# First layer of a two-layer graph network: queries ahead of keys, tile by tile, and selector constants copied by ScalarE

### Which function is being tuned?

```python
xn = _layernorm(x, axis=-1)                      # x: 256 nodes x 512
# attention of layer 0, 8 heads of 64
q, k, v = jnp.split(jnp.einsum('bnd,hd->bnh', xn, w_qkv), 3, axis=-1)
q = softmax(q, axis=-1) * scale                  # over the 64 of a head
k = softmax(k, axis=-2)                          # over the nodes
context = jnp.einsum('bhnd,bhne->bhde', k, v)
# graph part of layer 0: which pairs of the 8192 edges are linked
adj = adj.at[row, col].set(1.0)
adj = adj.at[col, row].set(1.0)
h = xn @ W + b                                   # then three steps of adj @ cur
```

### What does the change do?

In the list of weights q0 stands ahead of k0. TensorE runs 22 fillers in place of 30, transposes tile 0, makes the first query tile's first chunk, transposes tile 1, and goes on with the rest of the query tile and half of the keys; the counts come in runs of 12, 16, 12, 12 and 12 in place of 20, 20 and 24, with half of the keys, or one tile of queries or values, between them. VectorE normalises tile 0 before it prepares the edges, and its key maxima and query shift move to fit. GpSimd makes pick and spread no longer, and its other constants come before the roots of the variance; ScalarE copies pick and spread from the identity, and the experts' gate product waits for them.

```diff
@@ -52,7 +52,7 @@
         with nc.sbuf_tensor("raw_r", [P, RAWS, UNIT], f32r) as raw_r:
             pass
         raw = sb("raw", [P, RAWS, UNIT])
-        ORDER = ["k0", "q0", "v0", "gnn0", "out0", "w1t", "up0", "w2t", "down0",
+        ORDER = ["q0", "k0", "v0", "gnn0", "out0", "w1t", "up0", "w2t", "down0",
                  "gat1", "k1", "q1", "v1", "out1", "gat2", "up1", "down1"]
         unit_of, units = {}, []
         for name in ORDER:
@@ -232,6 +232,7 @@
         degree_ready = sem("degree_ready")
         kinv_ready, sign_loaded = sem("kinv_ready"), sem("sign_loaded")
         xn_less_one, sum_full = sem("xn_less_one"), sem("sum_full")
+        selectors = sem("selectors")
 
         w_high, w_low = sem("w_high"), sem("w_low")
 
@@ -316,17 +317,13 @@
                     nc.gpsimd.tensor_tensor(rstd[:, t:t + 1], veps[:, t:t + 1], minus_half[:, t:t + 1], ALU.pow)\
                         .then_inc(rstd_ready, 1)
 
-            roots(0)
             then(nc.gpsimd.memset(ones[:, :], 1.0))
             then(nc.gpsimd.affine_select(out=before[:, :], in_=ones[:, :], compare_op=ALU.is_gt, fill=0.0,
                                          base=0, pattern=[[1, P]], channel_multiplier=-1))
-            then(nc.gpsimd.memset(pick[:, :, :].bitcast(f32), 0.0))
-            fill(pick[:, :, :], 0, [[-1, 2 * H], [0, P]], 1)
-            then(nc.gpsimd.memset(spread[:, :, :, :].bitcast(f32), 0.0))
-            fill(spread[:, :, :, :], 0, [[-2, 8], [-1, 2], [0, FF]], 1)
             then(nc.gpsimd.memset(headmask[:, :, :], 0.0))
             fill(headmask[0:64, :, :], 0, [[2, C], [-1, H]], 0)
             fill(headmask[64:128, :, :], 1, [[2, C], [-1, H]], 0)
+            roots(0)
             pool.wait_ge(small_in, SMALLS)
             for a in range(2):
                 then(nc.gpsimd.tensor_tensor(attblk[:, :, a * H:(a + 1) * H], headmask[:, :, :],
@@ -355,8 +352,8 @@
                     act.wait_ge(*xT_read[i])
                 copy(xT[:, :, 0:P], bank[b][:, :].rearrange("p (c n) -> p c n", c=C)).then_inc(xT_ready[0], 1)
 
-            def mix_exps(L):
-                for m in range(C):
+            def mix_exps(L, parts=range(C)):
+                for m in parts:
                     act.wait_ge(kmax_ready, 2 * L + m // 2 + 1)
                     if L:
                         act.wait_ge(yT_full, 2)
@@ -416,13 +413,20 @@
             act.wait_ge(iota_bf_ready, 1)
             nc.scalar.activation(kmax[:, 0:1], iota_bf[:, 0:1], ACT.Sign).then_inc(sign_loaded, 1)
             act.wait_ge(turn_ready, 1)
-            steps_part(0, 8)
+            steps_part(0, 4)
             xT_part(0, 0)
-            steps_part(8, 20)
-            mix_exps(0)
-            steps_part(20, 40)
+            steps_part(4, 20)
+            act.wait_ge(consts, 1)
+            one_of = ident[0:2 * H, 0:2 * H].unsqueeze(2)
+            copy(pick[:, :, :], one_of.broadcast_to([2 * H, 2 * H, P])).then_inc(selectors, 1)
+            copy(spread[:, :, :, :].rearrange("p m a f -> p (m a) f"), one_of.broadcast_to([2 * H, 2 * H, FF]))\
+                .then_inc(selectors, 1)
+            mix_exps(0, (0, 1))
+            steps_part(20, 28)
+            mix_exps(0, (2, 3))
+            steps_part(28, 48)
             mix_q(0)
-            steps_part(40, 64)
+            steps_part(48, 64)
             mix_v(0, (6, 7))
             for t in range(T):
                 act.wait_ge(ek_full, t + 1)
@@ -792,21 +796,25 @@
             dve.wait_ge(iota_ready, 1)
             V.tensor_copy(iota_bf[:, :], iota_i[:, :]).then_inc(iota_bf_ready, 1)
             go(V.tensor_copy(iota_f[:, :], iota_i[:, 0:E0]))
-            for t in range(T):
-                dve.wait_ge(x_in[t], 16)
-                variance(0, t, xa[:, t, :])
+            dve.wait_ge(x_in[0], 16)
+            variance(0, 0, xa[:, 0, :])
+            dve.wait_ge(x_in[1], 16)
+            go(V.bn_stats(stats[:, 1, :], xa[:, 1, :]))
+            norm_rows(0, xn[:, 0, :], xa[:, 0, :], 0)
+            settle()
+            go(V.bn_aggr(mv[:, 1, :], stats[:, 1, :]))
+            settle()
+            V.tensor_scalar(veps[:, 1:2], mv[:, 1, 1:2], EPS, None, ALU.add).then_inc(var_ready, 1)
             dve.wait_ge(edges_in, 32)
             go(V.tensor_copy(edges[:, :, :], edges_i[:, :, :]))
             settle()
             go(V.tensor_scalar(radix[:, :], edges[:, 0, :], float(P), None, ALU.is_ge))
             V.tensor_scalar(turn[:, :], edges[:, 1, :], -1.0, 0.5, ALU.mult, ALU.add).then_inc(turn_ready, 1)
+            norm_rows(0, xn[:, 1, :], xa[:, 1, :], 1)
             settle()
             go(V.scalar_tensor_tensor(edges[:, 0, :], radix[:, :], -float(P), edges[:, 0, :], ALU.mult, ALU.add))
             settle()
             go(V.tensor_scalar(radix[:, :], radix[:, :], -FIELD - 1.0, 1.0, ALU.mult, ALU.add))
-            for t in range(T):
-                norm_rows(0, xn[:, t, :], xa[:, t, :], t)
-            xT_part(0, 1)
             settle()
             dve.wait_ge(iota_bf_ready, 1)
 
@@ -821,12 +829,16 @@
                                               ALU.is_equal)
                     ins.then_inc(onehot_ready, 1)
 
-            onehots(0, 20)
+            onehots(0, 2)
+            xT_part(0, 1)
+            onehots(2, 20)
             dve.wait_ge(sign_loaded, 1)
-            k_max(0)
-            onehots(20, 40)
+            k_max(0, (0,))
+            onehots(20, 30)
+            k_max(0, (1,))
+            onehots(30, 48)
             q_shift(0, (0, 1))
-            onehots(40, 60)
+            onehots(48, 60)
             dve.wait_ge(b_down_in, 16)
             go(V.tensor_copy(b_down_hi[:, :], b_down1))
             settle()
@@ -1213,16 +1225,17 @@
                                                   ident[:, :])
                     ins.then_inc(xT_full, 1)
 
-            def rows_of(name, banks, full, i, tiles=range(T)):
+            def rows_of(name, banks, full, i, tiles=range(T), chunks=range(C)):
 
                 w = Weight(name)
                 for t in tiles:
                     pe.wait_ge(xT_ready[t], i + 1)
-                    for c in range(C):
+                    for c in chunks:
                         if t == 0:
                             pe.wait_ge(*arrived(w.unit(c)))
                         ins = mm(bank[banks[t]][:, :], xT_at(c, t), w.at(c), start=c == 0, stop=c == C - 1)
-                    ins.then_inc(full, 1)
+                    if C - 1 in chunks:
+                        ins.then_inc(full, 1)
 
             def k_of(name, full, i, parts=range(C)):
 
@@ -1372,11 +1385,14 @@
                     mm(half(b, 0), iota_bf[:, 0:P], iota_bf[:, :], start=True, stop=True)
 
             pe.wait_ge(iota_bf_ready, 1)
-            idle_turns(1, 30)
+            idle_turns(2, 22)
             pe.wait_ge(consts, 1)
-            xT_made(0, xn, (0, 1))
+            xT_made(0, xn, (0, 1), (0,))
             idle_turns(2, 6)
-            k_of("k0", k_full, 0)
+            rows_of("q0", (0, 1), q_full, 0, (0,), (0,))
+            xT_made(0, xn, (0, 1), (1,))
+            rows_of("q0", (0, 1), q_full, 0, (0,), (1, 2, 3))
+            k_of("k0", k_full, 0, (0, 1))
 
             def counts(j0, j1):
                 for j in range(j0, j1):
@@ -1390,11 +1406,15 @@
                 return ins
 
             assert ET // 2 * P <= int(FIELD)
-            counts(0, 20)
-            rows_of("q0", (0, 1), q_full, 0)
-            counts(20, 40)
-            rows_of("v0", (6, 7), v_full, 0)
-            counts(40, 64).then_inc(sums_full, 1)
+            counts(0, 12)
+            k_of("k0", k_full, 0, (2, 3))
+            counts(12, 28)
+            rows_of("q0", (0, 1), q_full, 0, (1,))
+            counts(28, 40)
+            rows_of("v0", (6, 7), v_full, 0, (0,))
+            counts(40, 52)
+            rows_of("v0", (6, 7), v_full, 0, (1,))
+            counts(52, 64).then_inc(sums_full, 1)
             pe.wait_ge(ekT_ready, 4)
             ek_made(0, (4, 5))
             pe.wait_ge(q_shifted, 2)
@@ -1465,6 +1485,7 @@
             up("up0", 4, 6)
             gate_rows(0, 6)
             up("up0", 6, 7)
+            pe.wait_ge(selectors, 2)
             gate_spread(0, (4, 5, 7, 6))
             up("up0", 7, 8)
             for part in (range(0, 4), range(4, 8)):
```

### What did one profiled run look like?

One profiled execution on the slowest core, in us unless ns is written; L12 is line 12 of the kernel. 1 busy time (PEld: TensorE's weight loads), 2 busy tenths in 40 slices (PEclk: granted clock), 3 DMA queues, 4 the chain that ended last, 5 costly groups with the idle time before them and its releaser, 6 DMA issues.

```text
span 212.9 us, 2978 instructions
## 1 busy us (share of the span) xinstructions
PE 204.5 (96%) x1034; PEld 145.0 (68%) x1034; DVE 151.2 (71%) x433; ACT 70.0 (33%) x162; POOL 21.1 (10%) x36
## 2 busy tenths in 40 slices
PE   6999999999999999999999999999888999999994
PEld 4786465577577999874476888789684464588741
DVE  3799999978899662169365967989973688946302
ACT  2712866234220102145021158970155302104200
POOL 3860010000111100000024000000110002110000
PEclk9999999999999999999999999999999999999999
DMA  5999799945032230019000000000009200000002
GB/s 164 336 388 390 231 419 414 407 193 190 8 108 93 61 136 0 3 53 323 18 0 3 2 0 0 3 0 0 0 5 291 101 0 0 2 3 0 0 0 99
DMA packets 8957, 23.65 MB, mean 111 GB/s; under 512 B 2408, under 2 KB 2408, under 8 KB 8944
## 3 DMA queue, kind: packets, MB, share of 16 engines
q1 hardware_dynamic: 8656, 23.42, 30.5%
q10 hardware_dynamic: 288, 0.07, 0.1%
HBM read 22.95 MB, written 0.52 MB: 110 GB/s over the span
## 4 chain that ended last, share of the span: by engine, by line
PE 81%; DVE 15%; issue 2%; POOL 0%; ACT 0%; POOLq 0%; DVEq 0%
PE bank L1224 11%; PE bank L1316 10%; PE bank L1328 10%; PE bank L1198 9%; PE bank L1273 7%; PE bank L1372 6%; PE bank L1235 3%; PE bank L1279 3%; DVE ring L817 3%; PE bank L1386 3%; PE bank L1280 2%; PE bank L1340 2%; PE bank L1212 2%; DVE ring L820 2%; PE bank L1342 2%; PE bank L1341 2%
## 5 line engine op out<-in xcount | busy, mean ns | idle before, releaser
L1224 PE MATMUL bank<-raw,xT 128*128 128x512 f32 x56 | 25.0, 595 | 0.0
L316 POOL TENSOR_TENSOR rstd<-veps,minus_half 128x1 f32<-128x1 f32 x14 | 8.5, 609 | 151.3 <-DVE veps L590 128.5
L1316 PE MATMUL bank<-xT,raw 128*128 128x256 f32 x96 | 22.6, 385 | 0.0
L1372 PE MATMUL bank<-iota_bf 128*128 128x256 bf16 x134 | 20.1, 302 | 1.7 <-DVE iota_bf L793 1.7
L1328 PE MATMUL bank<-raw,ring 128*128 128x512 f32 x48 | 21.2, 594 | 0.0
L817 DVE TENSOR_SCALAR ring<-iota_bf,edges,radix 128x128 bf16<-128x128 bf16 x64 | 19.5, 340 | 0.0
L1316 PEld LDWEIGHTS bank<-xT,raw 128*128 128x128 f32 x96 | 17.6, 190 | 2.4
L1372 PEld LDWEIGHTS bank<-iota_bf 128*128 128x128 bf16 x134 | 14.6, 113 | 5.6 <-DVE iota_bf L793 1.7
L1224 PEld LDWEIGHTS bank<-raw,xT 128*128 128x128 f32 x56 | 10.2, 190 | 11.1 <-issue 11.0
L1328 PEld LDWEIGHTS bank<-raw,ring 128*128 128x128 f32 x48 | 9.0, 190 | 10.5 <-issue 10.4
L411 ACT ACTIVATE ring<-iota_bf,turn 128x256 bf16<-128x256 bf16 x32 | 13.3, 498 | 5.0 <-DVE turn L802 3.1
(11 more groups left out here) (267 smaller groups left out, 382.8 us busy)
## 6 DMA issues: line engine op xcount, KB each, us to landing
raw<-in_up SPq DMA_DIRECT2D x6, 512.0 KB, 9.3
raw<-in_down SPq DMA_DIRECT2D x6, 512.0 KB, 13.9
raw<-in_k SPq DMA_DIRECT2D x4, 512.0 KB, 5.8
raw<-in_q SPq DMA_DIRECT2D x4, 512.0 KB, 6.5
raw<-in_v SPq DMA_DIRECT2D x4, 512.0 KB, 7.5
raw<-in_out SPq DMA_DIRECT2D x4, 512.0 KB, 6.4
raw<-in_gat SPq DMA_DIRECT2D x4, 512.0 KB, 8.9
raw<-in_gnn SPq DMA_DIRECT2D x2, 512.0 KB, 11.1
```

What stands on the lines that cost most here:

```text
L1224: ins = mm(bank[banks[t]][:, :], xT_at(c, t), w.at(c), start=c == 0, stop=c == C - 1)
L1316: ins = mm(half(m // 2, m % 2), w.at(c, m * P, (m + 1) * P), xT_at(c), start=c == 0, stop=c == C - 1)
L1372: mm(half(b, 0), iota_bf[:, 0:P], iota_bf[:, :], start=True, stop=True)
```

### How fast was the old version?

| what | value |
|---|---|
| time, median of three runs | 214.72 us |
| span of the profiled execution | 212.9 us |
| TensorE matmul busy (PE) | 204.5 us, 96% |
| VectorE busy (DVE) | 151.2 us, 71% |
| ScalarE busy (ACT) | 70.0 us, 33% |
| GpSimd busy (POOL) | 21.1 us, 10% |
| chain that ended last | PE 81%, DVE 15%, issue 2% |
| one-hot rows of sources, L817, 64 of them | mean 340 ns |
| longest wait of ScalarE, for the key maxima (L624) | 8.4 us |
| granted TensorE clock, mean | 0.999 |

### Did it help?

Change in run time: -0.48%.

The changed kernel takes 213.43 us (median of 20 runs, 213.16 to 215.28); the kernel before, run beside it, 214.57 us (214.12 to 215.94). The ratio is 0.9952, with a 95% interval of 0.9932 to 0.9972: 0.5% faster, about 1.0 us of 214.6. The fastest executions, 213.16 and 214.12 us, are as far apart.

A forecast was written before the change was run, and what follows sets the result against it. The prediction took TensorE to bound the kernel through the opening; 0.87 us of earlier start plus 0.95 of stalls less 0.2 made 1.6 us, so 214.7 - 1.6 = 213.1 us, with a range of 212.3 to 214.6.

The forecast's parts named there:

- The waits: Opening, TensorE's counts: about 0.95 us of stalls for late one-hots beside GpSimd's selector constants would go, less 0.2 given back.
- The 0.2 held back for the end of the values: Values' end: 0.2 us given back because the query shift (2.6 us) sits in front of one-hot 48.
- shorter runs of counts: Opening, counts: shorter runs should keep VectorE's one-hots, about 0.32 us each, ahead of the counts but for the values' end.
- The earlier start: Start of TensorE's products: one chunk of queries, 0.86 us, done before 9.72 us; counted as 0.87 in the sum.
- The copies cost nothing: ScalarE, opening: the two copies fall in 8.4 us in which it waited for the key maxima, and cost nothing.
- Weights in time: Opening: first weight unit lands at 8.4 us; the keys' last at 13.0, TensorE getting there at 13.1: no new wait.
- Carried through to the end: Behind the counts: TensorE sets the order nearly without gaps, so the 1.6 us carries through, 214.7 to 213.1 us.
- The rival, that TensorE keeps its lower pace through the first products: First 3.4 us of products: half pace after fewer fillers and a pause, 3.4 us more, 216.5 us; no separate chance given.

### Why was the prediction right, and where one step was wrong?

Forecast were 213.1 us, in a range of 212.3 to 214.6, with a change within 1% as the likeliest; measured were 213.43 us and 0.5% less than before. The forecast gain was 1.6 us and the measured one about 1.0. The sum had two terms: an earlier start of the products, and the end of TensorE's waits for the one-hots that its counts use.

**The main cause.** Most of the gain comes from taking the two selector constants off GpSimd. While GpSimd filled them, from 7.3 to 13.8 us, VectorE's operations from one tile to another stood still until each fill was over: the first one-hot took 1.94 us instead of 0.32. That delay ran on through a chain of one-hots that VectorE makes only just ahead of their use, and TensorE waited for it in the first and in the last of its three runs of counts. With the constants moved to ScalarE and nothing else changed, the time fell by 0.5% (ratio 0.995, 0.992 to 0.998; fastest execution 213.38 us beside 214.06), and the stretch from the first count to the end of the last shrank from 21.55 to 20.72 us, which leaves no wait in it. With the new order of the products and the constants still on GpSimd the kernel was 0.6% slower than before (ratio 1.0058, 1.0023 to 1.0093). The page "SBUF — State Buffer" of the Trainium skill, section "Who interferes with whom", has the rule for it: VectorE in a mode that uses two ports and GpSimd share one pair of ports, and "Whoever issues first gets the shared pair for the whole instruction". The traces agree as far as the lengths go: with the fills behind GpSimd's roots of the variance, four VectorE operations in a row lasted 1.99, 2.02, 0.94 and 1.26 us, beside fills of 1.79, 2.00, 0.94 and 1.15. Which mode VectorE was in no trace shows.

**The waits (forecast 0.95 less 0.2): the cause right, the size right by two errors that cancel.** The stretch from the first count to the end of the last shrank by 0.71 us against the trace that the forecast was read from, and by 0.81 against a second trace of the same kernel. The cause was named in the forecast, GpSimd's fills beside the one-hots. But the 0.95 was too much: the waits in the runs of counts of that trace come to 0.71. Of the rest, 0.16 is the overlap of TensorE's records, as the forecast took the start at 9.72 us from the timeline and the end at 38.31 from the chain, where the timeline has 38.15; and 0.10 is the keys' own slower start (6.98 us in place of 6.88). The 0.2 held back for the end of the values was not needed, as no run of counts waited there. That the two nearly cancel is luck. That shorter runs of counts would help keep the one-hots ahead was not needed either: with the old runs of 20, 20 and 24 and the fills gone there was no wait.

**The earlier start (forecast 0.87): the step that failed.** The forecast said that one chunk of queries, 0.86 us, would be done before the old start of the products at 9.72 us, and counted it in full. Against that one trace the first count did start 0.85 us earlier (15.85 against 16.70), but not by the chunk: with both tiles transposed first and the query tile done whole, with no early chunk, the first count started at 15.71, and the ratio to before was 0.9945. And 0.48 of the 0.85 us was that trace's own: in a second trace of the same code the first count started at 16.22, because the 30 filler products took 5.03 us there and 6.27 in the first. Against it the term is 0.37 us. What is behind the 0.37 was not tried alone. Among what differs, tile 0 is normalised ahead of the edges, and the queries' first products need only tile 0's xT where the keys need both tiles. With the constants alone moved, the keys waited 0.18 us and started at 9.12, just behind VectorE's copy of the second tile (done at 9.02); with the query tile whole, the queries started at 8.82 without a wait.

The sum of the measured terms is 0.37 + 0.81 = 1.18 us by the second trace, near the 1.0 that the timings give, where the forecast had 1.6. The range held the overestimate of 0.6 us.

**The copies cost nothing: right.** ScalarE's copies of the two constants took 1.89 and 1.04 us, and ScalarE still waited 2.84 us for the key maxima. **Weights in time: right, with nothing to spare.** In the changed kernel TensorE waited for no weight unit before the counts' end; its one wait, 0.33 us ahead of the first chunk, was for ScalarE's copy of xT. But its first unit took only 5.0 us to land. With the same list of weights and the constants back on GpSimd the unit took 6.7 us, as the forecast had it, and the chunk waited for it until 8.55 us, 0.14 later.

**Carried through to the end: right, though the traces' spans hide it.** The lead of 1.54 us over the first trace of before stood unchanged up to 116.3 us. The trace of the changed kernel then lost 1.57 us to three microseconds of a granted clock of 0.5. In a second trace of the kernel before the clock fell in the same stretch (0.75 from 115 to 120 us).

**The rival, that TensorE keeps its lower pace through the first products, did not come.** The first chunk took 0.97 us from its start to the next product's, in place of 0.86, and the next six matmuls 2.58, which is the full pace.

### What carries over to other kernels?

Constants that are needed late should not be filled on GpSimd while VectorE paces the critical chain, and a reordering that puts more of VectorE's work beside such fills can lose what it was meant to win; look in the timeline for VectorE operations that last as long as the GpSimd operation beside them. Before an idle stretch or an early start is counted as a gain, ask whether one trace's start is typical: fillers on the path can take a microsecond more or less between two executions. And when a timed gain is missing from the spans of two traces, line the traces up step by step; a constant lead that vanishes at one place is not the change's doing.

### What did the runs show that was not expected?

- Of thirty filler products of 128x256 the first 27 ran 0.21 us apart in one execution, and the first 15 in another of the same kernel; the others ran 0.11 apart. The passage from one pace to the other lies at 7.5 us in the first trace and at 4.9 in the second. The granted clock stands at 1.00 in the rows of the first 8 us of both, so there the pace of the products says more than that column. The page "TensorE: Matmul & The Clock Gate" of the Trainium skill, section "What you observe", gives the passage to the faster pace a spread of 500 ns either way between runs; these two traces lie 2.6 us apart, and the measurement decides.
- A fill of 16 partitions holds VectorE's operation on 128 partitions for its whole length: the 16x2048 select, 2.00 us, held an operation on 64 columns for 2.02 us (0.23 without a fill beside it).
- The copy of VectorE from a bank of TensorE's results (0.69 us) was not lengthened when a 1.98 us fill ran beside it (7.40 to 9.38 us, the copy from 8.44), in the second trace of the kernel before.
